# Depthwise tap products moved from GpSimd to ScalarE and VectorE, and diagonal weights from VectorE to GpSimd

## The edit

Tap ("up", 3) goes to ScalarE's products, now five with the base; tap ("down", 3) goes to VectorE's chain, now ten. GpSimd makes no product of its own and adds four of ScalarE's to part. Its first addition waits until all five products of the unit are there. ScalarE issues the base product of a unit behind the other four instead of ahead of them. The diagonal weights of an image for TensorE, but for the first image's, are made by GpSimd instead of VectorE. Some small tiles share memory with squares, so that the fourth product tile fits.

```diff
-            ("cross", 2)]
+            ("down", 3), ("cross", 2)]
 MIDDLE = [("down", 2), ("up", 2)]
-ACT_TAPS = [MIDDLE + [("up", 1), ("down", 1)], MIDDLE[::-1] + [("up", 1), ("down", 1)]]
-POOL_TAPS = [("up", 3), ("down", 3)]
+SIDES = [("up", 1), ("down", 1), ("up", 3)]
+ACT_TAPS = [MIDDLE + SIDES, MIDDLE[::-1] + SIDES]
...
-        PART_STEPS = N_ACT - 1 + N_POOL
+        PART_STEPS = N_ACT - 1
...
             def add_product(u, n):
                 _, rows, cols, _ = place(u, *ACT_TAPS[u % 2][n])
-                pool.wait_ge(prod_ready, N_ACT * u + n + 1)
-                pool.wait_ge(part_step, PART_STEPS * u + n - 1)
+                pool.wait_ge(prod_ready, N_ACT * (u + 1))
+                if u + n > 1:
+                    pool.wait_ge(part_step, PART_STEPS * u + n - 1)
                 add_part(u, rows, cols, prod[:, n - 1, rows, cols])
-
-            def own_tap(u, n):
-                src, rows, cols, weight = place(u, *POOL_TAPS[n])
-                step = PART_STEPS * u + N_ACT - 1 + n
-                pool.wait_ge(part_step, step)
-                pool.tensor_scalar(own[:, rows, cols], src, weight, None, ALU.mult).then_inc(own_step, 1)
-                pool.wait_ge(own_step, N_POOL * u + n + 1)
-                add_part(u, rows, cols, own[:, rows, cols])
...
+            def make_dyn(b):
+                shape = [P, 2 * len(PE_TAPS), C]
+                diagonal = kept["ident_half"][:, :].rearrange("p (a c) -> p a c", a=1).to_broadcast(shape)
+                if b >= 2:
+                    pool.wait_ge(conv_done, 4 * (b - 1))
+                for t, full in ((tap_hi, dyn_hi), (tap_lo, dyn_lo)):
+                    t = t[:, b, :, :].bitcast(F32).rearrange("p t (o a) -> p (t o) a", a=1).to_broadcast(shape)
+                    last = pool.tensor_tensor(full[:, b % 2, :, :, :].rearrange("p t o c -> p (t o) c"),
+                                              diagonal, t, ALU.mult)
+                last.then_inc(dyn_ready, 1)
+
             pool.wait_ge(taps_known, 1)
+            pool.wait_ge(dyn_ready, 1)
             for u in range(UNITS):
                 for n in range(1, N_ACT):
                     add_product(u, n)
                 if u + 2 < UNITS:
                     split_low(u + 2)
-                for n in range(N_POOL):
-                    own_tap(u, n)
+                if u % 2 == 0 and u // 2 + 1 < B:
+                    make_dyn(u // 2 + 1)
                 add_inner(u)
...
                 def products(lo, hi):
                     if s + 1 < UNITS:
                         for n in range(lo, min(hi, N_ACT)):
-                            product(s + 1, n)
+                            product(s + 1, (n + 1) % N_ACT)
...
-                take(1)
+                take(2)
                 if e in range(UNITS):
                     norm(e, 1)
                 take(2)
                 if v >= 0:
                     finish(v, 1)
-                if s % 2 == 0 and (s + 2) // 2 < B:
-                    make_dyn((s + 2) // 2)
```

More of the change, by code:

```diff
@@ L84, in build @@
             ln1_wb=sb("ln1_wb", [B, 2, CR]),
+            fc2_t=sb("fc2_t", [P, T_GROUPS, P]),
             own_t=sb("own_t", [P, T_GROUP]),
@@ L92, in build @@
         )
[L93 to L96, removed]
         scans(nc, bank, kept, x, (k_td, k_dt, k_lr, k_rl), fc1, ln1_w, ln1_b, fc2, ln2_w, ln2_b,
@@ L564, in sem @@
             return ctx.enter_context(nc.semaphore(name))
-        N_DVE, N_ACT, N_POOL = len(DVE_TAPS), len(ACT_TAPS[0]), len(POOL_TAPS)
-        PART_STEPS = N_ACT - 1 + N_POOL
+        N_DVE, N_ACT = len(DVE_TAPS), len(ACT_TAPS[0])
+        PART_STEPS = N_ACT - 1
         VAR_STEPS = 2
@@ L577, in block_two @@
         crossed = sb("crossed", [P, 2, ROWS, W])
-        prod = sb("prod", [P, N_ACT - 1, ROWS, W])
-        own = kept["own"]
+        prod = sb("prod", [P, PART_STEPS, ROWS, W])
         part = sb("part", [P, 2, ROWS, W])
@@ L597, in block_two @@
         hid = sb("hid", [B, 3, CR])
-        hid_each = sb("hid_each", [B, T_GROUP, CR])
+        hid_each = squares[0:B, 0:T_GROUP * CR].rearrange("b (t r) -> b t r", t=T_GROUP)
         hid_stat = sb("hid_stat", [B, 4])
-        hid_own = sb("hid_own", [P, T_GROUP, B])
+        hid_own = squares[:, 256:256 + T_GROUP * B].rearrange("p (t b) -> p t b", t=T_GROUP)
         tap_all = sb("tap_all", [P, K * K, B])
@@ L625, in block_two @@
         prod_ready = sem("prod_ready")
-        own_step = sem("own_step")
         part_step = sem("part_step")
@@ L756, in product @@
                 if n == 0:
-                    if u >= 2:
+                    if u > 1:
                         act.wait_ge(inner_ready, u - 1)
@@ L861, in split_low, with make_dyn @@
                                   x_hi[:, u, :, 2:2 + W].bitcast(F32), ALU.subtract).then_inc(xlo_first, 1)
-            def make_dyn(b):
+            def make_dyn():
                 shape = [P, 2 * len(PE_TAPS), C]
                 diagonal = kept["ident_half"][:, :].rearrange("p (a c) -> p a c", a=1).to_broadcast(shape)
-                if b >= 2:
-                    dve.wait_ge(conv_done, 4 * (b - 1))
                 for t, full in ((tap_hi, dyn_hi), (tap_lo, dyn_lo)):
-                    t = t[:, b, :, :].bitcast(F32).rearrange("p t (o a) -> p (t o) a", a=1).to_broadcast(shape)
-                    last = dve.tensor_tensor(full[:, b % 2, :, :, :].rearrange("p t o c -> p (t o) c"),
+                    t = t[:, 0, :, :].bitcast(F32).rearrange("p t (o a) -> p (t o) a", a=1).to_broadcast(shape)
+                    last = dve.tensor_tensor(full[:, 0, :, :, :].rearrange("p t o c -> p (t o) c"),
                                              diagonal, t, ALU.mult)
@@ L977, in _ @@
             link(dve.tensor_tensor(tap_lo[:, :, :, :], tap[:, :, :, :], tap_hi[:, :, :, :].bitcast(F32), ALU.subtract))
-            make_dyn(0)
+            make_dyn()
             dve.tensor_copy(tap_cross[0:C, :, :], tap_all[0:C, K:2 * K, :])
```

## The computation

```python
pooled = x.mean((2, 3))
hdn = _ln(pooled @ w_fc1.T, ln1_w, ln1_b, axis=-1)
dyn_w = (hdn @ w_fc2.T).reshape(b * c, 1, K, K)          # K = 5: 25 taps for each image and channel
out = depthwise_conv(x, dyn_w, padding=2)
u = out.mean(1, keepdims=True)
s2 = jnp.square(out - u).mean(1, keepdims=True)
out = ln2_w * (out - u) * lax.rsqrt(s2 + EPS) + ln2_b    # over the channels
out = gelu(einsum('bchw,oc->bohw', out, w_expand), approximate=False)
gx = jnp.sqrt(jnp.sum(jnp.square(out), axis=(2, 3), keepdims=True))
nx = gx / (gx.mean(1, keepdims=True) + EPS)
out = g * (out * nx) + bt + out
out = einsum('bohw,co->bchw', out, w_shrink) + x
```

## Baseline

| | |
|---|---|
| median of three runs | 917.48 us (916.5 to 917.58) |
| the profiled execution | 917.29 us, span 915.6 us, mean granted clock 0.959 |
| busy share of the span | TensorE 90%, VectorE 68%, ScalarE 46%, GpSimd 62% |
| busy of 40 us, 660 to 700 us | TensorE 35.45, VectorE 31.93, ScalarE 31.99, GpSimd 38.88 us |
| busy of 40 us, 740 to 780 us | TensorE 35.42, VectorE 32.89, ScalarE 33.32, GpSimd 38.90 us |
| one of GpSimd's (600 to 860 us) | part<-part,prod 2232 to 2517 ns; inner 2362; x_lo 2008 |
| one of VectorE's | var 292 + 287 ns; rstd 953; normed 682; x 744; the small steps of the response about 1.1 us, shrink_now 954 ns |
| one of ScalarE's | mean_sq 279 ns; table load 1283; std 403; GELU 1107; squares of wide 1902 |

### Its profile

How to read it: one execution, slowest core, us unless ns; L and a number is a source line. 1 busy time by engine, 2 the same in 40 slices (tenths; PEclk the granted TensorE clock), 3 DMA queues, 4 the chain that set the end, 5 groups by cost and what they waited for, 6 DMA issues and landing times. The chain is left out here.

```text
span 915.6 us, 16129 instructions
## 1 busy us (share of the span) xinstructions
PE 824.0 (90%) x5639; PEld 674.4 (74%) x5639; DVE 620.2 (68%) x1125; ACT 419.1 (46%) x504; POOL 566.8 (62%) x477
## 2 busy tenths in 40 slices
PE   5999999999999999999998667789898989898775
PEld 5999999999999999999998544445454544445331
DVE  4666666666666666688888387577878787876622
ACT  4680006777730000000000345788787878786752
POOL 2333333333333333388888399999999999999900
PEclk9999999999999999999999687899999999999989
DMA  7750000000000000000000100000222222222113
GB/s 136 173 129 0 0 0 2 0 0 0 0 1 0 0 0 0 1 1 0 0 0 0 45 23 22 23 23 23 46 46 45 46 46 46 46 55 60 24 38 78
DMA packets 51190, 27.00 MB, mean 29 GB/s; under 512 B 40720, under 2 KB 49104, under 8 KB 51152
## 3 DMA queue, kind: packets, MB, share of 16 engines
q1 hardware_dynamic: 51152, 26.51, 13.0%
HBM read 9.98 MB, written 8.39 MB: 20 GB/s over the span
## 5 line engine op out<-in xcount | busy, mean ns | idle before, releaser
L490 PE MATMUL psum<-line_hi,taps_hi 128*128 128x256 f32 x1270 | 203.0, 292 | 12.1 <-DVE taps_lo L386 8.9
L504 PE MATMUL psum<-line_lo,taps_hi 128*128 128x256 f32 x1270 | 202.7, 291 | 0.8 <-DVE line_lo L439 0.8
L498 PE MATMUL psum<-line_hi,taps_lo 128*128 128x256 f32 x1270 | 202.5, 291 | 0.0
L439 DVE SCALAR_TENSOR_TENSOR line_lo<-psum,rest 128x256 fp32r<-128x256 f32 x254 | 108.1, 426 | 124.3 <-POOL rest L266 115.7
L266 POOL TENSOR_TENSOR rest<-x,line_hi 128x256 f32<-128x256 f32 x127 | 83.0, 654 | 169.3 <-DVE line_hi L430 169.3
L490 PEld LDWEIGHTS psum<-line_hi,taps_hi 128*128 128x128 f32 x1270 | 177.1, 192 | 13.3 <-issue 9.7
L504 PEld LDWEIGHTS psum<-line_lo,taps_hi 128*128 128x128 f32 x1270 | 176.8, 192 | 1.9 <-DVE line_lo L439 1.7
L498 PEld LDWEIGHTS psum<-line_hi,taps_lo 128*128 128x128 f32 x1270 | 177.1, 192 | 0.0
L266 POOL TENSOR_TENSOR rest<-by_h,line_hi 128x256 f32<-128x256 f32 x127 | 91.8, 722 | 83.4 <-DVE line_hi L430 83.4
L318 ACT ACTIVATE by_h<-x (+1 forms) x128 | 85.6, 669 | 106.3 <-DVE x L419 104.7
L714 POOL TENSOR_TENSOR part<-part,prod 128x960 f32<-128x960 f32 (+2 forms) x48 | 113.4, 2362 | 18.5 <-issue 13.9
(11 more groups left out here) (129 smaller groups left out, 1052.8 us busy)
## 6 DMA issues: line engine op xcount, KB each, us to landing
stage<-in_x_dram SPq DMA_DIRECT2D x32, 256.0 KB, 4.2
out_dram<-x SPq DMA_DIRECT2D x32, 256.0 KB, 4.3
crossed<-x SPq DMA_DIRECT2D x16, 256.0 KB, 3.6
crossed<-x SPq DMA_DIRECT2D x16, 240.0 KB, 3.7
fc_in<-in_L_conv_w_fc_dram SPq DMA_DIRECT2D x2, 100.0 KB
taps<-in_L_conv_k_td_dram SPq DMA_DIRECT2D x2, 80.0 KB, 3.5
taps<-in_L_conv_k_dt_dram SPq DMA_DIRECT2D x2, 80.0 KB, 3.6
taps<-in_L_conv_k_lr_dram SPq DMA_DIRECT2D x2, 80.0 KB, 3.8
```

The source lines that it names most:

```text
L439: dve.scalar_tensor_tensor(out=line_lo[:, (slot + 1) % SLOTS, :, part], in0=as_lines(line_ps[slot][:, 0:LINE]), scalar=0.0, in1=as_lines(r ...
L490: mm = pe.matmul(line_ps[slot][:, 0:LINE], taps_hi[:, s, d, :], line_hi[:, slot, :, d:d + WP], start=(d == 0), stop=(d == OFFSETS - 1))
L498: pe.matmul(line_ps[slot][:, 0:LINE], taps_lo[:, s, d, :], line_hi[:, slot, :, d:d + WP], start=False, stop=False, skip_group_check=True)
L504: mm = pe.matmul(line_ps[slot][:, 0:LINE], taps_hi[:, s, d, :], line_lo[:, slot, :, d:d + WP], start=False, stop=(d == OFFSETS - 1), skip_ ...
```

## Expected

GpSimd bounded the kernel before at 22.07 us per unit; afterwards a ring of waits at about 20.8 would. 13 x (22.07 - 20.8) = 16.5 us won, perhaps 1 us more in the last two units: 900 us, range 885 to 912.

## On the chip

Change in run time: -2.6%.

The kernel after the change takes 893.63 us, median of four runs (891.92 to 893.85), against 917.45 us for the kernel before: a ratio of 0.9738, 95% interval 0.9722 to 0.9755. That is 23.8 us less.

A forecast was written before the change was run, and what follows sets the result against it.

The forecast's parts named there:

- the prediction's first step: Tap stage, 540.30 to 827.18 us: GpSimd bounds every step, 13 units of 22.07 us; what other engines spare is worth nothing.
- a ring of waits: Each unit after: VectorE's last tap, GpSimd's sum and additions, ScalarE's products, variance, last taps; 20.3 us, about 20.8 with delays.
- the predicted path: GpSimd's sum into inner (2.4 us), four additions in order (9.2), then ScalarE's fourth product (1.1) and base product (1.1).
- The prediction's way to the other side: Additions waiting for all five products idle GpSimd; a unit costs over 22.2 us, total 920 us; slower by over 0.2%: 0.07.
- the response: Work in every second unit, after VectorE's last two taps, claimed to add about 2.2 us to the unit's chain of waits.
- The move of the diagonal weights: An image's two diagonal products on GpSimd, 1.3 to 1.5 us each, 1.4 per unit, beside the chain that sets the period.
- The order of the base product: ScalarE's base product, after its fourth product and ahead of the mean square, claimed to take 1.1 us of each unit's chain.
- The ends: Outside the 13 units: perhaps 1 us won in the last two; the 85 us behind 830 us, TensorE's expansion and shrink, stay.

## Review

### Why the prediction held, and where its terms were off

**The main cause.** In the kernel before, GpSimd was busy 38.9 of 40 us through the tap stage, and each of 13 units took 22.07 us, all of it GpSimd's own work. The change took two products and one addition, 7.8 us, out of each unit of GpSimd and gave back 1.26 us (two products of diagonal weights per two units). With the two tap products moved and nothing else, the kernel took 891.64 us, ratio 0.9723 (0.9707 to 0.9739); with everything else and the products left on GpSimd it took 932.25 us, 1.0167 (1.0150 to 1.0184). So the move of the two products brings the whole gain of 23.8 us. That GpSimd bounds the stage, and that relief elsewhere is worth nothing while it does, was the prediction's first step, and it held.

**Why only 1.76 us of a unit were won, not the 6.5 that GpSimd lost.** The prediction said that no engine's load would set the new period, but a ring of waits, 20.3 us of work and about 20.8 with delays. The trace after has such a ring, and a unit takes 20.31 us on average. Two runs tested it. Halving the length of GpSimd's additions took 12.7 us off the kernel (to 880.94 us), though GpSimd already idled over a quarter of the time: of 40 us it was busy 29. Halving ScalarE's sum of squares, 1.7 us a unit on an engine that is busy 36.3 of 40 us, moved the time by 1.5 us, to 892.13 against 893.63 us, within the intervals. So ScalarE's load was not the bound, and an engine with idle time was on the path. Nor was TensorE's load, busy 38.1 of 40 us: with the shorter additions it had the same work, and the time fell all the same.

**The path of the ring.** The prediction had it run through all four additions and then the fourth product. The chain does so in the first unit, up to 549.76 us, but not in the nine from 619.55 us on. There it leaves GpSimd after the second addition, in the unit shown at 707.86 us, and goes on over ScalarE and TensorE: the squares, two GELUs with an expansion between them, the last product. The fourth addition ends at about 712.7 us and the fourth product starts at 713.17, so the predicted path is only some 0.4 us shorter than the one that binds. That is why the wrong path gave nearly the right length: luck, as nothing in the prediction said that the two lie so close. The stretch over TensorE's expansion was read from the chain and not tried by itself.

The prediction's way to the other side was that GpSimd, waiting for all five products of a unit, would stretch the period over 22.2 us. It did not come: between 600 and 840 us GpSimd waited 73.5 us for VectorE's last tap ahead of its sums, and 5.2 us in all ahead of its additions.

**The term that was mis-sized: the response.** For a unit without it the predicted terms add up to 19.25 us, 19.75 with the delays; the trace has 19.85. For the response the prediction took 2.2 us from the kernel before, where its steps did take 2.1 to 2.2 us; the trace after shows 0.95 us more for a unit with it. Of the nine units from 619.55 us on four have the response, so this miss is 4 x 1.25 = 5.0 us there. That accounts for what the nine took less, 182.3 us against 9 x 20.8 = 187.2, and it is most of the 6.4 us between the predicted 900 and the measured 893.6. The first four units took 81.7 us against 83.2, on another path. The cost changed because of what GpSimd does at that moment. In the kernel before, VectorE's product that scales the shrink weights (shrink_now) took 1.08 to 1.09 us in five units, each time beside one of GpSimd's own tap products; with a sixth instance of 0.29 us the mean is 954 ns. Now it falls into GpSimd's wait for VectorE and takes 293 ns. With the two tap products moved and nothing else it took 292 ns, so moving them is what made it short. VectorE and GpSimd in the kernel before:

```profile
756.07 1.08 DVE L930 TENSOR_TENSOR shrink_now<-shrink_t,resp 128x128 f32<-128x128 f32 x1
```

```profile
755.91 2.81 POOL L726 TENSOR_SCALAR own<-x,tap_all 128x1008 f32<-128x1008 f32 x1
```

And in the kernel after:

```profile
739.81 0.29 DVE L928 TENSOR_TENSOR shrink_now<-shrink_t,resp 128x128 f32<-128x128 f32 x1
740.02 1.27 DVE L883 SCALAR_TENSOR_TENSOR inner<-crossed,tap_cross,psum 128x1024 f32<-128x1024 f32 x1
```

```profile
735.56 1.25 POOL L731 TENSOR_TENSOR dyn_lo<-ident_half,tap_lo 128x640 fp32r<-128x640 f32 x1
741.44 2.37 POOL L722 TENSOR_TENSOR inner<-inner,part 128x1024 f32<-128x1024 f32 x1 [4.62 <-DVE inner L883]
```

Between 736.8 and 741.44 us GpSimd does nothing, and the response lies in that gap. By the Trainium skill ("SBUF — State Buffer", section "Who interferes with whom") a VectorE instruction with two inputs in SBUF contends with a GpSimd instruction that reads SBUF, as its second input comes through an interface that both share. The trace agrees in the main: this product has both inputs in SBUF; the taps, with one in PSUM, took 1231 ns before and 1252 after. But it was not slow beside every instruction of GpSimd: the sixth instance in the kernel before, at 844.62 us, took 0.29 us although GpSimd began an addition at 844.65 us.

**The move of the diagonal weights.** The prediction had them cost GpSimd 1.3 to 1.5 us each, beside the ring. They took 1.26 us each and lay in GpSimd's idle time. With them back on VectorE alone the kernel took 898.24 us, 4.6 us more than the change, so this part helped, if only little. In its profile about 2 us of that lie ahead of the first sum and about 2 us in the 13 units, where VectorE's wait of 3.8 us ahead of the variance hid most of the 4.8 us that an image's weights take there.

**The order of the base product.** The prediction counted 1.1 us of the ring for a base product behind the others, and left it there. The price was right, and it is the part of the change that costs time: issued first again, the kernel took 882.53 us, 11.1 us less than the change. While ScalarE waited up to 1.45 us for an addition to free its first product tile, the base product could have run, since the sum that it waits for was already there at 703.2 us. With the base first TensorE is busy 39.5 of 40 us at full granted clock, 2.4 GHz, and a unit takes 19.56 us; TensorE's load is close to the next bound. It follows that with the products moved the weights are worth 891.64 - 882.53 = 9.1 us when the base comes first and 4.6 us when it comes last: in the latter case the ring hides half of them. So the two other parts of the change, one worth 9.1 us and the other costing 11.1, nearly cancel, and the two products moved alone give about the time of the whole change.

**The ends.** The prediction had about 1 us won in the last two units and the rest of the stage unchanged. The first sum came 2.4 us earlier. With the diagonal weights back on VectorE it stood at 539.91 instead of 537.88 us, so 2.0 of the 2.4 hang on their move; the prediction had this end at nothing. The stretch behind the fourteenth sum took 1.7 us more; why was not tried.

**The clock.** In the kernel before, TensorE's granted clock was 0.84 and 0.87 in the 40 us windows from 540 to 620 us and 0.96 in most windows behind. As the chain of waits is GpSimd alone there, the lower clock was beside the path; that it cost nothing is read from the chain and was not tried by itself. In the kernel after, the clock is 1.00 from 620 to 820 us. From 540 to 620 us it is 0.88 and 0.94, and there it is on the path: at 557.69 us, after TensorE had waited 1.8 us for VectorE, an expansion of four matmuls took 2.01 us at a granted clock of 0.52, which is the level of 1.2 GHz; at 710.98 us, at 1.00, it took 1.15. The expansions at 578.23 and 598.61 us do the same, with 2.07 and 1.98 us at 0.52 and 0.54. What this costs the kernel was not tried.

```profile
557.69 2.01 PE psum L1100 x4
```

### What to carry to other kernels

When one engine is full and the others are not, take work off it, but size the gain by the next ring of waits, not by the work that leaves: here 6.5 us left a unit and 1.8 us came back as time. Look for the wait at which the new path enters an engine, and put into it whatever doesn't depend on it: one line that runs an independent product during such a wait was worth 11 us, almost half of what the whole change gave. A price read beside a saturated engine is a price of that state: here the response took 2.1 to 2.2 us a time beside a full GpSimd and added 0.95 us once GpSimd had gaps.

### What the runs showed of the hardware

The same VectorE product of 640 columns, with both inputs in SBUF, takes 0.82 us while GpSimd has nothing to do (both of the first image's, from 513.63 us on) and 2.02 and 2.82 us on average beside GpSimd's work from 600 to 860 us of the kernel before. The contention has two sides: in the change with the weights back on VectorE, GpSimd's x_lo took 2303 ns on average, and 2006 with the weights on GpSimd. And it isn't always VectorE that waits: in the kernel before, the second image's product of 532.04 us took 0.82 us, and GpSimd's addition that began 0.01 us behind it took 2.86 us instead of 2.21.

```profile
513.63 0.82 DVE L868 TENSOR_TENSOR dyn_hi<-ident_half,tap_hi 128x640 fp32r<-128x640 f32 x1
```

```profile
L704 POOL TENSOR_TENSOR x_lo<-x,x_hi 128x1024 fp32r<-128x1024 f32 x10 | 23.0, 2303 | 0.0
```

The first row is of the kernel after, the second of the one with the weights back on VectorE. So the work cost VectorE 4.8 us per image and costs GpSimd 2.5, although VectorE would need 1.6 beside an idle GpSimd.

Also, a product with a scalar per partition was dearer on GpSimd than a sum of two tiles of the same size, 2814 ns against 2352 for 1008 columns; on ScalarE the same product took 1.13 us.
